# Attention context summed over normalised rows, with the value weights applied once at the end

## The chip, the cores and the metric

The kernel runs on one core of one Trainium2 chip. The metric is device microseconds (us) of one execution. The core has a matrix engine (TensorE, PE in the profile; its weight loads are listed as PEld), VectorE (DVE), ScalarE (ACT), GpSimd (POOL) and SyncE (SP, which here issues transfers). They run side by side and wait for one another on semaphores.

## The reference, cut to what matters

One layer of a graph network over 6250 nodes with 256 features and 100000 edges: a graph attention, a linear attention over all nodes ("mix"), and a mixture of experts. Only the mix is touched:

```python
xn = layernorm(x)                      # 6250 x 256
qkv = xn @ Wqkv                        # 256 x 768
q, k, v = split(qkv, 3)                # each 8 heads of 32
q = softmax(q, over the 32 of a head) * 32 ** -0.5
k = softmax(k, over the nodes)
context = einsum('bhnd,bhne->bhde', k, v)      # 32 x 32 per head
out = einsum('bhde,bhnd->bhne', context, q)    # then @ Wout, and a layernorm
```

## The kernel before

The program runs phases one after the other, with a barrier between the first and the rest: the node phase (normalisation and every projection of a node), tables of edges, the edge phase, a dense phase, the experts and the last sum. The change lies in `node_phase` alone, and nothing of the next phase is started before it ends.

**The node loop.** The nodes are cut into 50 tiles of 125 rows; two tiles make a group, with `j` 0 and 1. Everything is in fp32. Each engine has its own instruction list in a fixed order. For tile n, TensorE projects the turned normalised rows `xnT` in four products, each of two halves of the 256 features: `project(n, j, 0, ...)` gives graph q and k (512 columns, into `pqk`), 1 gives graph v and skip (512 columns, `pvs`), then the next tile's rows are turned (`turn`, L497, into `pT`), then 2 gives mix q and k (512 columns, `pmqk`) and 3 gives the mix values (256 columns, `pmv`). All four are L505. A product of the trace with its two halves is four matmul records.

VectorE takes `pqk` and `pvs` with a bias (L338 to L350), sums the exponentials of the previous tile (L328, L332), takes the maximum and the running maximum of `pmqk` (L356, L361), shifts the queries (L364), and in the first tile of a group also makes the statistics (L309, L314) and the normalised rows `xn` (L322) of the next group. ScalarE keeps `xnT` (L464), keeps the keys `kmix` (L473), takes the exponential of the queries (L475) and keeps the values in `vmix` (L477), which has a column of ones beside each 128 values. GpSimd makes the reciprocal roots, `xnb` and `qm`; SP issues loads and stores.

**After the loop.** The largest key of every column is found and spread over the rows (L526, L531, L535, and VectorE's L389 to L394). Then the context loop (`tiles`) goes over the 50 tiles with two buffers `ek`: VectorE subtracts the maximum (L399), which waits until the product of the tile before last has freed the buffer; ScalarE takes the exponential (L485); and TensorE adds one product for each half of the keys (L543) into `pcx`, 129 columns wide. The 129th column is the sum of the exponentials.

**The tail.** For both halves VectorE divides by the sum (L405, L406) and clears what is not of the same head (L408). TensorE turns the result (L551), VectorE copies it (L410), TensorE multiplies by the output weights (L555), and VectorE copies the product to `mixmat` (L412), which the dense phase uses.

Of the kernel before, what the change touches and what calls it, by code (L numbers as in the profile page):

```python
# [27 lines left out]
P = 125  # L28
# [145 lines left out]
def node_phase(nc, c, used, x, w, kv_d, s1_d, qm_d):  # L174


    with ExitStack() as ctx:
        def sb(name, shape, dt=F32):
            return ctx.enter_context(nc.sbuf_tensor("n_" + name, shape, dt))
# [13 lines left out]
        vmix = sb("vmix", [P, NT, KC, 129])  # L193
# [23 lines left out]
        cxT = sb("cxT", [128, KC, 128])  # L217
        pT = ps("pT")
# [13 lines left out]
        s_g = [sem(f"proj{g}_made") for g in range(4)]  # L232
# [7 lines left out]
        s_vm = sem("mixv_kept")  # L240
# [6 lines left out]
        s_ks, s_ek, s_cx = sem("key_shifted"), sem("key_exp"), sem("context_added")  # L247
        s_cn, s_cT, s_cTc = sem("ctx_scaled"), sem("ctx_product"), sem("ctx_kept")
# [55 lines left out]
        def _(dve):  # L304
# [11 lines left out]
            def normalise(g):  # L316
                dve.wait_ge(s_rstd, g.i + 1)
                if g.within(2, NGR):
                    dve.wait_ge(s_xnb, 2 * g.i - 2)
                    dve.wait_ge(s_T, 2 * g.i - 2)  # L320
                for j in range(2):
                    dve.tensor_scalar(xn[:, g.b, j, :], xt[:, g.b, j, :], mv[:, j, 0:1], rstd[:, j:j + 1],  # L322
                                      ALU.subtract, ALU.mult).then_inc(s_xn, 1)
# [80 lines left out]
            for cc in range(KC):  # L404
                cnt.chain(dve.reciprocal(rz[:, cc:cc + 1], pcx[cc][:, 128:129]))  # L405
                cnt.chain(dve.tensor_scalar(cxn[:, cc, :], pcx[cc][:, 0:128], rz[:, cc:cc + 1], MD ** -0.5,  # L406
                                            ALU.mult, ALU.mult))
                dve.tensor_tensor(cxn[:, cc, :], cxn[:, cc, :], headmask[:, :], ALU.mult).then_inc(s_cn, 1)  # L408
# [6 lines left out]
        def _(pool):  # L415
            pool.memset(power[:, 0, :], -0.5).then_inc(s_pw, 1)
            pool.memset(power[:, 1, :], EPS).then_inc(s_pw, 1)
            pool.memset(vmix[:, :, :, 128:129], 1.0).then_inc(s_one, 1)
# [41 lines left out]
        def _(act):  # L460
            def keep_turned(n, b):
                act.wait_ge(s_T, n + 1)
                wait(act, s_g[3], n - 1)
                act.activation(xnT[:, b, :, :], pT[:, 0:2 * P].rearrange("p (c n) -> p c n", c=KC),  # L464
                               ACT.Copy).then_inc(s_Tc, 1)

            def body(g):
                for j in range(2):
                    n = 2 * g.i + j
                    if j == 0 or g.within(0, NGR - 1):  # L470
                        keep_turned(n + 1, 1 - j)
                    act.wait_ge(s_eqr, n + 1)
                    act.activation(kmix[:, ds(n, 1), :].rearrange("p a d -> p (a d)"), pmqk[0:P, D:2 * D],  # L473
                                   ACT.Copy).then_inc(s_km, 1)
                    act.activation(eq[:, j, :], eq[:, j, :], ACT.Exp).then_inc(s_eq, 1)  # L475
                    act.wait_ge(s_g[3], n + 1)
                    act.activation(vmix[:, ds(n, 1), :, 0:128].rearrange("p a c d -> p (a c) d"),  # L477
                                   pmv[0:P, 0:D].rearrange("p (c d) -> p c d", c=KC), ACT.Copy).then_inc(s_vm, 1)
# [11 lines left out]
        def _(pe):  # L490
# [17 lines left out]
            def body(g):  # L508
                for j in range(2):
# [7 lines left out]
                    project(n, j, 3, pmv[0:P, 0:D], lambda cc: wm[:, cc, 2 * D:3 * D], [s_vm])  # L517
# [11 lines left out]
            pe.wait_ge(s_vm, NT)  # L529
# [8 lines left out]
            def context(k, b):  # L538
# [3 lines left out]
                for cc in range(KC):  # L542
                    m = pe.matmul(pcx[cc][:, 0:129], ek[:, b, cc * 128:(cc + 1) * 128],  # L543
                                  vmix[:, ds(n, 1), cc, :].rearrange("p a d -> p (a d)"),
                                  start=isinstance(k, int) and n == 0, stop=isinstance(k, int) and n == NT - 1)
                m.then_inc(s_cx, 1)

            tiles(pe, context)
            pe.wait_ge(s_cn, KC)
# [1536 lines left out]
```

## Time and profile before

| | us |
|---|---|
| three runs | 2729.37, 2730.16, 2726.41; median 2729.37 |
| the profiled execution, its own time | 2731.91 |
| its span, first to last instruction | 2730.2 |
| node loop, first normalised row to last value product | about 20 to 336 |
| context loop | 340.8 to 388.0 |
| tail of the node phase | 388.0 to 393.8 |

The median of the runs is 2.5 us below the profiled execution, and 1.7 us of that execution lie outside the span. [...]

### The profile page before, as it was taken

What the parts mean: (1) busy time and instruction counts of PE and PEld (TensorE: products, weight loads), DVE (VectorE), ACT (ScalarE), POOL (GpSimd) and SP (SyncE); (2) the same over time, 40 slices, a digit from 0 to 9 for tenths busy, and PEclk for the clock granted to TensorE, in tenths of its full rate; (3) what the DMA queues carried; (4) which work ended last, traced back from release to release, by engine and by line L of the source; (5) the groups of instructions that cost most, each with busy time, mean ns of one, the idle gap of its engine ahead of it and who ended that gap; (6) DMA issues with size and microseconds to landing.
All of it is one profiled execution on the core that took longest, in us unless ns stands there. A gap on an engine that the chain in (4) does not pass through costs nothing. (4 is left out here: it accounts for less than half of the span.)

```text
span 2730.2 us, 51332 instructions
## 1 busy us (share of the span) xinstructions
PE 2174.8 (80%) x9168; PEld 1496.5 (55%) x9169; DVE 2083.8 (76%) x6464; ACT 1314.6 (48%) x4776; POOL 1421.7 (52%) x1563
## 2 busy tenths in 40 slices
PE   7999956787887777877778778748999999388880
PEld 3555443555555555555555455527888887266660
DVE  4666534999999999999999999945888887444446
ACT  1222220577776677666777677753444443122220
POOL 2222202776666666666666666403777777244440
PEclk9999987899999999999999999979999999599995
DMA  3333303776666666666666666423221222233338
GB/s 103 104 102 104 96 24 101 236 231 195 192 195 200 198 193 191 195 197 201 194 191 194 205 199 200 137 85 110 70 76 58 75 70 63 62 96 97 100 84 288
DMA packets 196244, 390.09 MB, mean 143 GB/s; under 512 B 41501, under 2 KB 113453, under 8 KB 196065
## 3 DMA queue, kind: packets, MB, share of 16 engines
q0 software_dynamic: 97024, 259.51, 33.6%
q1 hardware_dynamic: 91026, 121.99, 14.2%
q10 hardware_dynamic: 8015, 6.92, 0.8%
q14 instruction: 154, 1.26, 0.1%
q8 instruction: 25, 0.41, 0.1%
HBM read 326.99 MB, written 61.11 MB: 142 GB/s over the span
## 5 line engine op out<-in xcount | busy, mean ns | idle before, releaser
L867 POOL DMA_INDIRECT e_kv<-kv_rows,e_idx x880 | 859.8, 977 | 499.9 <-ACT e_wv L1049 226.1
L1049 ACT ACTIVATE e_wv<-e_kv,e_ex 128x65 f32<-128x65 f32 x3520 | 871.7, 337 | 127.2 <-PE e_pa L1112 124.0
L1102 PE MATMUL e_pq<-slots,e_ohT 125*128 x1760 | 505.9, 412 | 64.1 <-DVE e_ohT L899 49.3
L1112 PE MATMUL e_pa<-e_wv,e_oh 128*125 128x260 f32 x1760 | 507.6, 412 | 14.2 <-ACT e_wv L1049 5.7
L1102 PEld LDWEIGHTS e_pq<-slots,e_ohT 125*128 125x128 f32 x1760 | 322.8, 198 | 213.6 <-issue 176.7
L911 DVE TENSOR_TENSOR e_prod<-e_pq,e_kv 128x512 f32<-128x512 f32 x440 | 297.7, 677 | 68.2 <-issue 49.3
L1112 PEld LDWEIGHTS e_pa<-e_wv,e_oh 128*125 128x125 f32 x1760 | 304.6, 193 | 78.8 <-ACT e_wv L1049 14.4
L917 DVE TENSOR_REDUCE e_score<-e_prod 128x8 f32<-128x512 f32 x440 | 297.3, 676 | 4.5 <-issue 1.0
L1811 POOL DMA_INDIRECT expert_rows<-m_y,m_dest x108 | 127.6, 1182 | 189.9 <-DVE m_y L1893 182.5
L932 DVE SCALAR_TENSOR_TENSOR slots<-slots,e_keep,e_pa 125x260 f32 x440 | 208.9, 475 | 15.6 <-PE e_pa L1112 9.2
L1665 PE MATMUL d_pffn<-d_W,d_fT 128*125 128x256 f32 x800 | 188.2, 384 | 0.0
L891 DVE TENSOR_TENSOR e_oh<-iota,e_row 128x250 f32<-128x250 f32 x440 | 177.8, 404 | 3.6 <-issue 2.8
L1691 PE MATMUL d_ph<-d_hT,d_W 128*128 128x250 f32 x800 | 173.1, 373 | 0.0
L899 DVE TENSOR_SCALAR e_ohT<-e_rb,lane 125x256 f32<-125x256 bf16 x440 | 159.9, 364 | 3.4 <-DMA e_rb<-step_rows 3.4
L1665 PEld LDWEIGHTS d_pffn<-d_W,d_fT 128*125 128x125 f32 x800 | 148.2, 190 | 20.5
L1691 PEld LDWEIGHTS d_ph<-d_hT,d_W 128*128 128x128 f32 x800 | 142.4, 189 | 26.9
L1346 POOL DMA_INDIRECT token_rows<-d_tok,d_idx x100 | 126.4, 1264 | 28.9 <-issue 25.7
L439 POOL TENSOR_TENSOR n_qm<-n_eq,n_hm 125x256 f32<-125x256 f32 x50 | 30.9, 617 | 205.7 <-DVE n_hm L332 205.7
L1621 ACT ACTIVATE d_fT<-d_ph,d_bf 128x250 f32<-128x250 f32 x200 | 94.0, 470 | 89.7 <-PE d_ph L1691 89.7
L1880 DVE TENSOR_TENSOR m_hid<-m_pu,x_be 125x256 f32<-125x256 f32 x108 | 45.9, 425 | 108.6 <-PE m_pu L1958 43.2
L1927 ACT ACTIVATE m_hid<-m_hid 125x256 f32<-125x256 f32 x108 | 45.0, 417 | 167.7 <-DVE m_hid L1880 167.7
L1958 PE MATMUL m_pu<-x_We,m_tkT 128*125 x432 | 119.5, 400 | 0.6 <-issue 0.6
(288 smaller groups left out, 3389.0 us busy)
## 6 DMA issues: line engine op xcount, KB each, us to landing
e_rb<-step_rows SPq DMA_DIRECT2D x55, 512.0 KB, 5.4
e_kv<-kv_rows,e_idx POOLq DMA_INDIRECT x880, 3.8
m_tk<-token_rows SPq DMA_DIRECT2D x108, 126.0 KB
kv_rows<-n_kv SPq DMA_DIRECT2D x50, 252.0 KB
f_ya<-expert_rows SPq DMA_DIRECT2D x25, 448.0 KB
n_xt<-in_x_dram SPq DMA_DIRECT2D x25, 250.0 KB
skip_rows<-n_s SPq DMA_DIRECT2D x50, 125.0 KB
mixq_rows<-n_qm SPq DMA_DIRECT2D x50, 125.0 KB
```

Of the source, the lines that this page charges most:

```text
L867: pool.indirect_dma_start(out=kv[:, k.ring, s, j, :], out_offset=None, in_=kv_d[:, :], in_offset=bass.IndirectOffsetOnAxis(ap=idx[:, k.rin ...
L891: dve.tensor_tensor(oh[:, s % OR, :, :], c.iota[0:EP, 0:P].unsqueeze(1).broadcast_to([EP, 2, P]), st.row[:, ds((k.c * SPC + s) * 2, 2)].un ...
L899: dve.tensor_scalar(ohT[:, s % OR, :, :], rb[0:P, k.ring, s, :].rearrange("p (j e) -> p j e", j=2), c.lane[0:P, 0:1], None, ALU.is_equal). ...
L911: dve.tensor_tensor(prod[:, :, :], pq[s % 2][0:EP, :].rearrange("p (j d) -> p j d", j=2), kv[:, k.ring, s, :, 0:D], ALU.mult).then_inc(S[" ...
L917: dve.tensor_reduce(score[:, k.ring, :, 2 * s:2 * s + 2].rearrange("p h j -> p j h"), prod[:, :, :].rearrange("p j (h d) -> p j h d", h=H) ...
L932: dve.scalar_tensor_tensor(slot, slot, st.keep[:, ds(q, 1)], pa[s % 2][0:P, 0:SLOT], ALU.mult, ALU.add).then_inc(S["added"], 1)
L1049: m = act.activation(w4[:, j, h, :], kv[:, k.ring, s, j, D + h * VH:D + (h + 1) * VH], ACT.Copy, scale=ex[:, k.ring, h, 2 * s + j:2 * s + ...
L1102: m = pe.matmul(pq[s % 2][0:EP, j * D:(j + 1) * D], ohT[:, s % OR, j, :], c.slots[:, ds(n + 1, 1), 0:D].rearrange("p a d -> p (a d)"), sta ...
L1112: m = pe.matmul(pa[s % 2][0:P, 0:SLOT], oh[:, s % OR, j, :], wv[:, k.place(s), j, :], start=j == 0, stop=j == 1)
L1665: x = pe.matmul(pffn[0:P, t * D:(t + 1) * D], fT[:, f, t * P:(t + 1) * P], W2[:, f, :], start=f == 0, stop=f == NF - 1)
L1691: x = pe.matmul(ph[f % 2][:, 0:2 * P], W1[:, cc, f * 128:(f + 1) * 128], hT[:, cc, :], start=cc == 0, stop=cc == KC - 1)
L1811: pool.indirect_dma_start(out=xp.y_d[:, :], out_offset=bass.IndirectOffsetOnAxis(ap=dest[:, t.place(TU):t.place(TU) + 1], axis=0), in_=y[: ...
```

## The change

The mix values are no longer projected in the node loop: `project(n, j, 3, ...)` is gone. ScalarE instead copies the normalised rows into `xk`, with one column of ones behind the 256 features. The context loop multiplies the exponentials with these rows, 257 columns instead of 129. In the tail, the two sums (128 x 256 each) are copied out of PSUM, turned in four 128 x 128 blocks, copied again, and multiplied by the value weights in four products of 128 columns; the division and the mask then read this product in `pvs`. This uses sum over n of k(n) (xn(n) Wv) = (sum over n of k(n) xn(n)) Wv.

```diff
-        vmix = sb("vmix", [P, NT, KC, 129])
+        xk = sb("xk", [P, NT, D + 1])
+        gx = wg[:, :, 0:D]
+        gxT = wg[:, :, D:2 * D].rearrange("p c (k n) -> p c k n", k=KC)
...
                 if g.within(2, NGR):
                     dve.wait_ge(s_xnb, 2 * g.i - 2)
                     dve.wait_ge(s_T, 2 * g.i - 2)
+                    dve.wait_ge(s_xk, 2 * g.i - 2)
...
             dve.wait_ge(s_cx, NT)
             for cc in range(KC):
-                cnt.chain(dve.reciprocal(rz[:, cc:cc + 1], pcx[cc][:, 128:129]))
-                cnt.chain(dve.tensor_scalar(cxn[:, cc, :], pcx[cc][:, 0:128], rz[:, cc:cc + 1], MD ** -0.5,
+                dve.tensor_copy(gx[:, cc, :], pcx[cc][:, 0:D]).then_inc(s_gx, 1)
+            for cc in range(KC):
+                cnt.chain(dve.reciprocal(rz[:, cc:cc + 1], pcx[cc][:, D:D + 1]))
+            dve.wait_ge(s_gT, 1)
+            dve.tensor_copy(gxT[:, :, :, :], pqk[:, :].rearrange("p (c k n) -> p c k n", c=KC, k=KC)).then_inc(s_gTc, 1)
+            dve.wait_ge(s_cv, 1)
+            for cc in range(KC):
+                cnt.chain(dve.tensor_scalar(cxn[:, cc, :], pvs[:, cc * 128:(cc + 1) * 128], rz[:, cc:cc + 1], MD ** -0.5,
                                             ALU.mult, ALU.mult))
...
-                wait(act, s_g[3], n - 1)
+                wait(act, s_g[2], n - 1)
...
-                    act.wait_ge(s_g[3], n + 1)
-                    act.activation(vmix[:, ds(n, 1), :, 0:128].rearrange("p a c d -> p (a c) d"),
-                                   pmv[0:P, 0:D].rearrange("p (c d) -> p c d", c=KC), ACT.Copy).then_inc(s_vm, 1)
+                    act.wait_ge(s_xn, n + 1)
+                    act.activation(xk[:, ds(n, 1), 0:D].rearrange("p a d -> p (a d)"), xn[:, g.b, j, :],
+                                   ACT.Copy).then_inc(s_xk, 1)
...
-                    project(n, j, 3, pmv[0:P, 0:D], lambda cc: wm[:, cc, 2 * D:3 * D], [s_vm])
...
-                    m = pe.matmul(pcx[cc][:, 0:129], ek[:, b, cc * 128:(cc + 1) * 128],
-                                  vmix[:, ds(n, 1), cc, :].rearrange("p a d -> p (a d)"),
+                    m = pe.matmul(pcx[cc][:, 0:D + 1], ek[:, b, cc * 128:(cc + 1) * 128],
+                                  xk[:, ds(n, 1), :].rearrange("p a d -> p (a d)"),
...
+            pe.wait_ge(s_xk, NT)
             tiles(pe, context)
+            for cc in range(KC):
+                pe.wait_ge(s_gx, cc + 1)
+                for k in range(KC):
+                    t = pe.transpose(pqk[:, (cc * KC + k) * 128:(cc * KC + k + 1) * 128], gx[:, cc, k * 128:(k + 1) * 128],
+                                     c.ident[:, :])
+            t.then_inc(s_gT, 1)
+            pe.wait_ge(s_gTc, 1)
+            for cc in range(KC):
+                for k in range(KC):
+                    m = pe.matmul(pvs[:, cc * 128:(cc + 1) * 128], gxT[:, cc, k, :],
+                                  wm[:, k, 2 * D + cc * 128:2 * D + (cc + 1) * 128], start=k == 0, stop=k == KC - 1)
+            m.then_inc(s_cv, 1)
```

## Rows read from the trace of the kernel before

**Rows 1.** The page: busy time and share of TensorE; granted clock in 40 slices.

```profile
PE 2174.8 (80%) x9168; PEld 1496.5 (55%) x9169; DVE 2083.8 (76%) x6464; ACT 1314.6 (48%) x4776; POOL 1421.7 (52%) x1563
...
PEclk9999987899999999999999999979999999599995
```

**Rows 2.** Windows: stretch, length, busy per engine (instructions), clock, DMA share, GB/s.

```profile
60.00:335.00 275.00, 275.00 (x795) 139.96 (x794) 170.58 (x544) 58.77 (x175) 75.50 (x129) 1.00 0.32 101
340.80:388.00 47.20, 36.10 (x200) 27.18 (x200) 20.40 (x48) 20.18 (x49) 0.00 (x0) 0.96 0.00 1
388.00:393.80 5.80, 2.76 (x6) 1.47 (x6) 2.65 (x8) 0.00 (x0) 0.00 (x0) 0.59 0.00 0
```

**Rows 3.** Groups by line, 0 to 420 us: count | busy us, mean ns | idle before.

```profile
L505 PE MATMUL n_pmv<-n_wm,n_xnT 128*125 128x256 f32 x200 | 51.3, 379 | 0.0
L543 PE MATMUL n_pcx<-n_vmix,n_ek 125*128 (+1 forms) x200 | 36.1, 307 | 12.6 <-ACT n_ek L485 11.7
L477 ACT ACTIVATE n_vmix<-n_pmv 125x256 f32 (+1 forms) x50 | 18.9, 377 | 0.0
```

**Rows 4.** Timeline of one tile of the node loop: start us, us, instruction.

```profile
202.12 0.38 PE L497 MATMUL n_pT<-ident,n_xn 125*128 125x125 f32 x2
...
202.54 0.38 ACT L464 ACTIVATE n_xnT<-n_pT 128x250 f32<-128x250 f32 x1 [2.34 <-PE n_pT L497]
...
204.06 1.03 PE L505 MATMUL n_pmv<-n_wm,n_xnT 128*125 128x256 f32 x4
...
204.92 1.88 PE L505 MATMUL n_pqk<-n_wg,n_xnT 128*125 128x512 f32 x4
...
205.27 0.74 DVE L322 TENSOR_SCALAR n_xn<-n_xt,n_mv,n_rstd 125x256 f32<-125x256 f32 x2
...
205.75 0.41 ACT L475 ACTIVATE n_eq<-n_eq 125x256 f32<-125x256 f32 x1
...
206.95 0.42 DVE L338 TENSOR_TENSOR slots<-n_pqk,n_bias 125x256 f32 x1 [0.94 <-PE n_pqk L505]
...
208.35 0.38 PE L497 MATMUL n_pT<-ident,n_xn 125*128 125x125 f32 x2
```

**Rows 5.** Timeline at the end of the node loop.

```profile
334.69 1.03 PE L505 MATMUL n_pmv<-n_wm,n_xnT 128*125 128x256 f32 x4
...
335.23 0.41 DVE L361 TENSOR_TENSOR n_rmax<-n_rmax,n_pmqk 125x256 f32<-125x256 f32 x1
...
335.70 0.43 PE L526 MATMUL n_pT<-ident,n_rmax 125*128 125x125 f32 x2
```

**Rows 6.** Timeline of two tiles of the context loop.

```profile
361.10 0.71 PE L543 MATMUL n_pcx<-n_vmix,n_ek 125*128 x4 [0.29 <-ACT n_ek L485]
...
361.98 0.42 DVE L399 TENSOR_TENSOR n_ek<-n_kmix,n_mb 125x256 f32<-125x256 f32 x1 [0.59 <-PE n_pcx L543]
362.43 0.42 ACT L485 ACTIVATE n_ek<-n_ek 125x256 f32<-125x256 f32 x1 [0.60 <-DVE n_ek L399]
...
362.98 0.52 PEld L543 LDWEIGHTS n_pcx<-n_vmix,n_ek 125*128 125x128 f32 x4 [0.49 <-issue]
```

**Rows 7.** Windows: the context loop soon after its start.

```profile
342.00:344.00 2.00, 1.70 (x8) 1.41 (x7) 0.62 (x2) 0.83 (x2) 0.00 (x0) 0.50 0.00 0
346.00:350.00 4.00, 3.04 (x18) 2.30 (x18) 1.94 (x5) 1.67 (x4) 0.00 (x0) 1.00 0.00 0
```

**Rows 8.** Timeline of the tail of the node phase.

```profile
388.03 0.17 DVE L405 RECIPROCAL n_rz<-n_pcx 128x1 f32<-128x1 f32 x1 [1.25 <-PE n_pcx L543]
388.23 0.35 DVE L406 TENSOR_SCALAR n_cxn<-n_pcx,n_rz 128x128 f32<-128x128 f32 x1
...
389.75 0.29 PEld L551 LDWEIGHTS n_pT<-ident,n_cxn 128*128 128x128 f32 x2 [1.96 <-DVE n_cxn L408]
389.76 0.69 PE L551 MATMUL n_pT<-ident,n_cxn 128*128 128x128 f32 x2 [1.77 <-DVE n_cxn L408]
390.48 0.42 DVE L410 COPY n_cxT<-n_pT 128x256 f32<-128x256 f32 x1 [0.78 <-PE n_pT L551]
390.96 1.36 PEld L555 LDWEIGHTS n_pqk<-n_wo,n_cxT 128*128 128x128 f32 x4 [0.92 <-DVE n_cxT L410]
390.96 2.08 PE L555 MATMUL n_pqk<-n_wo,n_cxT 128*128 128x256 f32 x4 [0.52 <-DVE n_cxT L410]
393.07 0.69 DVE L412 COPY mixmat<-n_pqk 128x512 f32<-128x512 f32 x1 [2.17 <-PE n_pqk L555]
```

More of the change, by code:

```diff
@@ L231, in node_phase @@
         s_Tc = sem("xnT_made")
-        s_g = [sem(f"proj{g}_made") for g in range(4)]
+        s_g = [sem(f"proj{g}_made") for g in range(3)]
         s_qk = sem("qk_taken")
@@ L239, in node_phase @@
         s_km = sem("mixk_kept")
-        s_vm = sem("mixv_kept")
+        s_xk = sem("xn_kept")
         s_rm = sem("rmax_made")
@@ L247, in node_phase @@
         s_ks, s_ek, s_cx = sem("key_shifted"), sem("key_exp"), sem("context_added")
+        s_gx, s_gT, s_gTc, s_cv = sem("gram_kept"), sem("gram_turned"), sem("gramT_kept"), sem("gram_v")
         s_cn, s_cT, s_cTc = sem("ctx_scaled"), sem("ctx_product"), sem("ctx_kept")
@@ L417, in _ @@
             pool.memset(power[:, 1, :], EPS).then_inc(s_pw, 1)
-            pool.memset(vmix[:, :, :, 128:129], 1.0).then_inc(s_one, 1)
+            pool.memset(xk[:, :, D:D + 1], 1.0).then_inc(s_one, 1)
             pool.wait_ge(s_pw, 2)
@@ L528, in _ @@
             pe.wait_ge(s_mdve, 1)
-            pe.wait_ge(s_vm, NT)
             for cc in range(KC):
```

## Prediction

> **What bounds the kernel now.** I read the page first, then windows, then the timeline of each stage that the diff touches. The page says only that TensorE is busy 80% of the whole and that its clock is mostly full [rows 1]. The share of the span that the diff touches is the node phase, which must end before anything else begins, so each microsecond of it counts in full if it lies on the path there.
>
> In the node loop the window of 275 us has TensorE busy for 275.00 us, clock 1.00, with VectorE at 170.58, ScalarE at 58.77 and transfers at 0.32 of the DMA engines [rows 2]. A busy TensorE need not be one at its peak, so I look at one tile: the turns of two successive tiles start at 202.12 and 208.35, 6.23 us apart, and in between every product starts where the one before stops issuing [rows 4]. TensorE bounds this loop, and what leaves its queue there leaves the time, as long as nobody else becomes late.
>
> In the context loop TensorE is busy 36.10 of 47.20 us and the others less than half [rows 2]. Nobody is full: it is a ring. A product starts at 361.10 and lasts 0.71; the shift that may reuse its buffer starts at 361.98, the exponential at 362.43, and the product of that buffer with its weight load at 362.98 [rows 6]. That is 1.88 us for two tiles, since two buffers go round; 25 turns of 1.88 are 47.0, the length of the loop. In the tail one engine always waits for the other.
>
> **Part 1, the value product leaves the node loop.** It starts at 204.06 and the next product at 204.92: 0.86 us of issue for its four passes of 256 columns, 0.214 each. The mean of 379 ns and the 1.03 us of the row include the end of the pipe, under which the next product already runs, so 51.3 us of busy time [rows 3] is not the price; 50 x 0.855 = 42.8 is. In the last tile it was not in anybody's way: it starts at 334.69, the running maximum ends at 335.64, and the turn that needs this maximum starts at 335.70 [rows 5], 0.15 after the value product has ended issuing. Without the product the turn waits for the maximum all the same. So 49 tiles save: 49 x 0.855 = -41.9 us.
>
> Is anyone late at 6.23 - 0.86 = 5.37 us per tile? The product of the next tile would start at 204.06; it needs `xnT`, which is kept at 202.92. VectorE ends `xn` at 206.01, and the q and k that it takes next would be ready at 206.95 - 0.86 = 206.09: 0.08 us of slack, in the first tile of each group only [rows 4]. If it comes a little late TensorE does not feel it, because `pqk` is wanted free again only a tile later. Over a window VectorE has 170.58 / 275 = 62% and would have 72% of the shorter one. The turn at 208.35 is the one that needs this `xn`: 2.34 us after 206.01, and 1.5 in the shorter tile. ScalarE, GpSimd and SP are emptier; the transfers' share goes from 0.32 to 0.37. The copy into `xk` replaces the copy of 377 ns [rows 3]. It reads SBUF as the exponential does, at 0.41 [rows 4], and no longer waits for a projection; the price is 0.03 us on an engine busy 21%, so nothing. If that cover were gone it would be 50 x 0.03 = 1.5 us. The new wait of VectorE on `xk` ahead of `xn` asks for tiles two groups back, whose copies ended about one tile before; behind it in VectorE's queue would stand the q and k of the next tile. I price it at nothing. The waits on the missing semaphores and a memset of 50 instead of 100 columns on GpSimd, which lies in the first 3 us under the loads, are nothing too.
>
> [...]
>
> **Part 2, 257 columns instead of 129 in the context loop.** The trace has no such product, so it is bounded by neighbours. From below nothing: if the four passes were bound by their loads, more columns would be free. They are now: 129 columns stream in half of 0.214, 0.107, while the loads of the group take 0.52 for four, 0.13 each [rows 6], and 3 x 0.13 + 0.307 [rows 3] gives the 0.70 seen. With 257 columns the columns are the longer: 3 x 0.214 + 0.379 = 1.02, the value product's 1.03 with one column more. So +0.32 per ring of two tiles, 25 x 0.32 = +8.0 us. From above: if in each ring the two products of 4 x (0.13 + 0.214) = 1.38 stood one after the other, TensorE itself would set 2.75 per ring, +0.87, +21.8 us. I take the lower since the value product has loads of the same size hidden. TensorE alone then wants 2 x 0.86 = 1.71 plus at most two first loads of 0.13, 1.97, and the ring is 2.20, so the ring stays the bound.
>
> The clock is 0.50 between 342 and 344 and 1.00 from 346 on [rows 7]; ahead of the loop TensorE has only the few small steps that spread the maximum. At that level the present tile is bound by loads and a little faster than it would be by columns; the new one takes the 2.08 us of the row with four passes of 256 columns at 0.50 [rows 8]. Some two tiles more of this kind cost +1.5 us (0 to 3). Sum of the part: +9.5 us.
>
> **Part 3, the tail.** Now it is 5.77 us: from 388.0 to 393.76 [rows 8]. New: two copies of 128x256 out of PSUM, of the kind of L410 at 0.42, overlapping to 0.8; the turns of the second half, a pair of 0.43 at full clock [rows 5] to 0.69 in the tail, to 1.3 or 1.55; the copy of 128x512, L412's 0.69, to 2.05 or 2.3; eight passes of 128 columns with eight loads, at full clock 7 x 0.13 + 0.307 = 1.2, at half 1.36 for four loads [rows 8] doubled, 2.7; to 3.3 or 5.1 with handovers. The two reciprocals (0.17 and a handover, 0.2 each) now lie under the turns: -0.4. So +2.9 at full clock, +4.7 at half. The clock reads 0.59 over the tail [rows 2], so I take +3.8. If the tail stayed at full clock altogether, the last product would also lose about 1.0: +1.5 is the lower end.
>
> **Sum.** -41.9 + 9.5 + 3.8 = -28.6 us, of which all lies on the path. On the profiled execution: 2731.9 - 28.6 = 2703.3; its time is 2.5 above the median of the runs, so 2700.8, say 2701. The phases behind only start earlier. Their clock also changes level in places [rows 1], which can move them by a microsecond or two.
>
> **Rivals.**
> First, a context loop bound by TensorE with loads exposed: 2.75 per ring. For it speaks that no row shows 257 columns with weights that come fresh from ScalarE; against it the hidden loads of the node loop. -41.9 + 21.8 + 1.5 + 3.8 = -14.8, 2714.6. Chance 0.07.
> Second, the node loop doesn't give its 0.86 in every tile, because VectorE's 0.08 us of slack in the first tile of a group runs out and TensorE ends up waiting for it. For it speaks that slack; against it the tile of distance between filling and freeing `pqk`. If one tile of two gains nothing, 24 x 0.855 = 20.5 are lost: -8.1, 2721. Chance 0.06.
> Third, slower than before: the clock stays at 0.50 through the whole context loop. Then two tiles take 2 x 2.08 = 4.16 if one is ended before the next starts, 2 x 1.71 = 3.42 if they follow without a gap; with the middle, 3.8, the loop takes 95 us, +48: -41.9 + 48 + 3.8 = +9.9, 2739. It decides from 3.63 us per ring on (47.2 + 41.9 - 3.8 + 5.5 = 90.8 over 25). For it speaks the 0.50 just after the start; against it that the present loop, with TensorE busy 3.04 of 4 us, came back to 1.00 and stayed [rows 7], and the new one keeps it busier. Chance 0.03.
> Fourth, more gain: the clock rises at once in the busier context loop, the tail stays at full clock, and later phases fall well: -41.9 + 7 + 1.5 - 2 = -35.4, 2694. Chance 0.06.
> That the change does nothing is excluded by the rows: the product is in the bounding queue.
>
> **How the numbers follow.** My forecast has 0.78, and its own range is -33 to -24. The range to be given reaches a bit into the first and the fourth: 2693 to 2709. I hold 0.2% (5.5 us) for what a measurement of this kernel can tell from no change. Faster: forecast, first, second and fourth, 0.96 (0.01 of the second ends nearer to zero): 0.95. Slower 0.03, less what ends within: 0.02. Within: 0.03.
>
> **What would show each step.** Turns 5.37 us apart in the node loop, TensorE busy in all of the window, no wait of TensorE on VectorE; a context ring of 2.2 us, product 1.03, its loop some 56 to 57 us long, with clock 1.00 after a few microseconds; a tail of 8.5 to 10.5 us. The node phase should end near 365 instead of 393.8. The prediction is wrong if the turns stay more than 5.5 us apart, if the ring is above 2.4, or if the edge phase behind takes another time than before by over 3 us.

## The result: 2709.8 us, 17.5 us less than before

Beside the kernel before on the same chip (2727.89 us, 2725.12 to 2730.16), the changed kernel took **2709.81 us** (median of 4 runs, 2707.54 to 2713.73). The ratio is **0.9936**, with a 95% interval of [0.9918, 0.9953]. By this ratio it is 17.5 us less, between 12.8 and 22.4 (the two medians lie 18.1 apart). The forecast of 28.6 us less lies outside this interval, and 2709.8 is 0.8 us above the range that was given. The profiled execution took 2710.32 us, its span 2708.6; that is 21.6 less than the profiled execution of the kernel before, so the two traces show more of the gain than the medians do.

**Where the time went, by stage.** Each number is read from one profiled execution. "Tables" is what lies between the node phase and the first gather, "edge" runs from the first gather by indices to the first instruction of the dense phase, "dense" from there to the first expert.

| stage, us | before | after | forecast |
|---|---|---|---|
| start of the context loop | 340.82 | 298.62 (-42.2) | -41.9 |
| context loop | 47.17 | 59.41 (+12.2) | +9.5 |
| tail of the node phase | 5.77 | 8.66 (+2.9) | +3.8 |
| end of the node phase | 393.8 | 366.7 (-27.1) | -28.6 |
| tables of edges | 59.2 | 59.6 (+0.4) | only earlier |
| edge phase | 1356.8 | 1361.1 (+4.3) | only earlier |
| dense phase | 538.0 | 538.8 (+0.8) | only earlier |
| experts and rest | 382.4 | 382.4 | only earlier |

The stage that the diff touches gives back nearly what was forecast; the changed kernel loses part of it in a phase whose code the diff doesn't touch.

The page of the changed kernel, busy time and granted clock (TensorE's, as a share of full speed; the traces have it at 1.00 or 0.50, and a stretch in between saw both), against [rows 1]:

```profile
PE 2151.3 (79%) x8980; PEld 1464.7 (54%) x8981; DVE 2083.8 (77%) x6467; ACT 1315.7 (49%) x4776; POOL 1422.3 (53%) x1563
...
PEclk9999976999999999999999999979999999699995
```

VectorE has as much work as before and TensorE 23.5 us less. The clock line looks as before, apart from the fall at the context loop, which comes earlier.

Windows of the changed kernel (columns as in [rows 2]): the node loop, the first microseconds of the context loop, the whole of it, and the tail.

```profile
60.00:290.00 230.00, 229.91 (x597) 102.43 (x596) 161.99 (x530) 58.68 (x171) 72.85 (x126) 1.00 0.33 118
...
300.00:302.00 2.00, 2.00 (x6) 1.52 (x5) 0.42 (x1) 0.42 (x1) 0.00 (x0) 0.50 0.00 0
...
298.60:358.00 59.40, 55.54 (x200) 36.14 (x200) 20.41 (x48) 20.19 (x49) 0.00 (x0) 0.95 0.00 1
...
358.00:366.70 8.70, 4.72 (x19) 2.83 (x18) 4.00 (x11) 0.00 (x0) 0.00 (x0) 0.76 0.00 0
```

TensorE is still busy for all of the node loop, so it remains the bound there. In the context loop it is now busy 55.5 of 59.4 us. That looks like a bound, but the next view and the kernel with four buffers (below) show that it is still a ring.

Timeline of the changed kernel: three product starts of the node loop, then one ring of the context loop, against [rows 4] and [rows 6].

```profile
285.62 1.88 PE L515 MATMUL n_pmqk<-n_wm,n_xnT 128*125 128x512 f32 x4
287.34 1.88 PE L515 MATMUL n_pqk<-n_wg,n_xnT 128*125 128x512 f32 x4
289.06 1.88 PE L515 MATMUL n_pvs<-n_wg,n_xnT 128*125 128x512 f32 x4
...
352.50 2.00 PE L551 MATMUL n_pcx<-n_xk,n_ek 125*128 x8 [0.31 <-ACT n_ek L495]
...
353.79 0.42 DVE L403 TENSOR_TENSOR n_ek<-n_kmix,n_mb 125x256 f32<-125x256 f32 x1 [1.03 <-PE n_pcx L551]
354.25 0.42 ACT L495 ACTIVATE n_ek<-n_ek 125x256 f32<-125x256 f32 x1 [1.04 <-DVE n_ek L403]
354.80 1.60 PEld L551 LDWEIGHTS n_pcx<-n_xk,n_ek 125*128 125x128 f32 x8 [0.70 <-issue]
```

The wide products follow each other at 1.72 us without a gap. A ring of two context tiles goes from 352.50 to 354.80, 2.30 us. From the start of a product to the shift that may reuse its buffer it takes 1.29 us, where it took 0.88 [rows 6]. From the shift to the next product's weight load it is 1.01, as before (1.00). The whole lengthening sits in the product. One by one, the four passes of such a product start 0.32, 0.22 and 0.22 us apart and the last takes 0.38; in the kernel before it was 0.21, 0.11, 0.11 and 0.27 (product at 361.10). In both the first pass behind a gap takes 0.10 more than the next ones, and each pass has become 0.10 longer.

The tail of the changed kernel (timeline), against [rows 8]:

```profile
358.07 0.76 DVE L409 COPY n_wg<-n_pcx 128x256 f32<-128x256 f32 x2 [1.67 <-PE n_pcx L551]
358.55 0.77 PE L561 MATMUL n_pqk<-ident,n_wg 128*128 128x128 f32 x4 [0.52 <-DVE n_wg L409]
359.42 0.69 DVE L413 COPY n_wg<-n_pqk 128x512 f32<-128x512 f32 x1 [0.32 <-PE n_pqk L561]
360.17 1.16 PE L567 MATMUL n_pvs<-n_wm,n_wg 128*128 128x128 f32 x8 [0.85 <-DVE n_wg L413]
361.37 0.35 DVE L416 TENSOR_SCALAR n_cxn<-n_pvs,n_rz 128x128 f32<-128x128 f32 x1 [1.25 <-PE n_pvs L567]
...
363.89 2.08 PE L576 MATMUL n_pqk<-n_wo,n_cxT 128*128 128x256 f32 x4 [0.52 <-DVE n_cxT L420]
366.00 0.69 DVE L422 COPY mixmat<-n_pqk 128x512 f32<-128x512 f32 x1 [2.17 <-PE n_pqk L576]
```

The eight passes of the value product took 1.16 us, the price written down for full clock (1.2). The last product still pays 2.08, since the clock had fallen by then.

Now the edge phase. One step of it on VectorE and the gathers of it on GpSimd, as groups (count, shortest/median/longest in ns, start of the first and the last), of the kernel before:

```profile
L932 DVE SCALAR_TENSOR_TENSOR slots<-slots,e_keep,e_pa x440: 465/476/486, 507.9 to 1809.0; 125x260 f32 x147
...
L867 POOL DMA_INDIRECT e_kv<-kv_rows,e_idx x880: 941/947/1300, 453.0 to 1754.3; - x176
```

and of the changed kernel:

```profile
L953 DVE SCALAR_TENSOR_TENSOR slots<-slots,e_keep,e_pa x440: 465/473/486, 481.5 to 1786.6; 125x260 f32 x147
...
L888 POOL DMA_INDIRECT e_kv<-kv_rows,e_idx x880: 940/947/1308, 426.3 to 1732.2; - x176
```

The same 440 steps, of the same duration, lie 1301.1 us apart before (1809.0 - 507.9) and 1305.1 after. No instruction is longer; there is more between them. The experiments ask why.

### The profile page after: what moved, and what is told of

It reads as the page before. It is cut to its first block and busy times, and to the rows that moved or that the text cites. A ratio compares the mean times of both kernels' runs of the same rounds, so it can differ in the third digit from the quotient of the medians.

```text
span 2708.6 us, 50916 instructions
## 1 busy us (share of the span) xinstructions
PE 2151.3 (79%) x8980; PEld 1464.7 (54%) x8981; DVE 2083.8 (77%) x6467; ACT 1315.7 (49%) x4776; POOL 1422.3 (53%) x1563
## 5 line engine op out<-in xcount | busy, mean ns | idle before, releaser
L1712 PEld LDWEIGHTS d_ph<-d_hT,d_W 128*128 128x128 f32 x800 | 142.8, 190 | 27.2
```

What stands on the lines that cost most here:

```text
L1712: x = pe.matmul(ph[f % 2][:, 0:2 * P], W1[:, cc, f * 128:(f + 1) * 128], hT[:, cc, :], start=cc == 0, stop=cc == KC - 1)
```

## Experiments

All kernels are compared with the kernel before on the same chip. Where stage lengths are quoted they are of one execution each, and single executions of one kernel differ in total, from the shortest to the longest, by 3 to 13 us (the kernel before by 9 to 17 in its longer series). So a theory is judged by ratios first, and one stage length of one execution settles little by itself.

### The new loop alone, with the old context
```
- m = pe.matmul(pcx[cc][:, 0:D + 1], ek[...], xk[:, ds(n, 1), :]...
+ m = pe.matmul(pcx[cc][:, 0:129], ek[...], xk[:, ds(n, 1), cc * 128:cc * 128 + 129]...
```
and the tail is that of the kernel before. This kernel leaves out the value weights, so its context is not that of the values; only its time is of use.

> The changed node loop alone: no value product, rows kept in xk; the context loop reads 129 of the columns of xk per half and the tail is that of the kernel before, so the context is not that of the values (this part of the computation is changed). My first theory (each part costs what its own stretch shows, and the phases behind lose something of their own): node loop 42.2 shorter than before, context loop 47.2 and tail 5.8 as before, so the node phase ends 42 us earlier than before, near 352; the run is then about 42 less a loss of 4 to 9 us behind: 2690 to 2694. Rival (nothing is lost behind, the changed kernel lost more in its own node phase than its profile shows): 2686, 42 below before.

Measured: 2692.07 us (2688.93 to 2692.76), ratio 0.9858 [0.984, 0.9876], -38.8 us. The context loop starts at 300.45, lasts 47.96, the tail 5.47; the node phase ends at 353.9. The group of its context products:

```profile
L545 PE MATMUL n_pcx<-n_xk,n_ek 125*128 (+1 forms) x200 | 37.1, 315 | 12.4 <-ACT n_ek L489 11.2
```

So the removed product alone ends the node phase 39.9 us earlier (42 had been expected), and the wider context and longer tail are what takes some back: 353.9 against 366.7. Its edge phase takes 1357.2, about as before. The 4 to 9 us that the expectation wanted lost behind the node phase are not lost here: what lengthens the edge phase seems to have come in with the context or the tail, not with the loop.

### Is it TensorE's instruction list?
The change shortens TensorE's list; 115 instructions were assumed. Counted by the records of the two traces it is 123 (60 weight loads, 60 passes, 3 others). This kernel is the changed one with 115 waits that are always met, ahead of the loop:
```
+ for _ in range(115): pe.wait_ge(s_one, 1)
```

> The changed kernel with 115 waits, all already satisfied or hidden under the first load, at the head of TensorE's instruction list, so that TensorE's code of the later phases lies about where it lay before. Theory (the 5 to 9 us lost behind the node phase come from where TensorE's code of the long edge loop lies, seen as longer stalls at each turn of that loop): the edge phase goes from 1360 back to about 1356 us and the time from 2710 to 2701 to 2705. Rival (start time of the phase, or VectorE's code, or chance): edge phase 1360, 2710 within 2 us.

Measured: 2712.26 us, 0.9931 [0.9913, 0.9949], edge phase 1361.2: no different from the changed kernel. The trace has only 58 records more on TensorE, since two waits share one instruction, so this kernel doesn't reach the old length. Later kernels (below) decide it.

### Is it the time at which the edge phase starts?
The changed kernel with a pause at the end of the node phase:
```
+ dve.wait_ge(s_ek, NT)
+ dve.memset(kmix[:, :, :], 0.0)
+ dve.memset(xk[:, :, :], 0.0)
```

> The changed kernel with a pause of about 27 us (two large memsets on VectorE) at the end of the node phase, so that the edge phase starts near 453 us as before. Theory (where the code lies sets the loss): edge phase 1360 as in the changed kernel, time 2710 + 27 = 2737. Rival (the moment at which the later phases start sets it): edge phase 1356, time 2728 to 2732, that of before.

Measured: 2737.53 us (12 runs), 1.0029 [1.0018, 1.004]. The pause took 27 us and the first gather starts at 453.3, as in the kernel before (453.0). Still the kernel is 8 us slower than before. The start alone is not the reason: what is lost behind the node phase is lost also when that phase ends as late as before. Where it is lost is less clear. In the profiled execution (2741.67 us, 4 above the median) the edge phase took 1358.9, 2.1 more than before and not the 1360 of the expectation, and the dense phase 546.0, 8.0 more. The pause also adds two instructions to VectorE's list.

### A ring of four buffers
```
- ek = sb("ek", [P, 2, D])
+ ek = sb("ek", [P, 4, D])
...
- wait(dve, s_cx, n - 1 ...)
+ wait(dve, s_cx, n - 3 ...)
```
with the context loop unrolled by four tiles on all three engines.

> The changed kernel with four buffers ek in the context loop instead of two. Theory (the context loop is a ring: shift, exponential, product of 1.1 us, with two buffers): with four buffers TensorE itself bounds it, 4 passes of 0.214 to 0.24 per tile, so the loop goes from 59.3 to 44 to 50 us and the time by 10 to 15 down, to 2695 to 2700. Rival (each product of 257 columns itself needs 1.15 us of TensorE, loads exposed, so TensorE was the bound already): the loop stays at 57 to 59 and the time at 2710.

Measured: 2696.88 us, 0.9875 [0.9854, 0.9896]. The context loop takes 46.59 instead of 59.41. A window of it:

```profile
310.00:345.00 35.00, 35.00 (x163) 30.51 (x161) 16.05 (x38) 15.82 (x38) 0.00 (x0) 1.00 0.00 0
```

Busy 35.00 of 35.00: only now is TensorE the bound. The two buffers were it, as the forecast had it. The 163 records are 40.75 products, 0.86 us each: 0.21 us for a pass of 257 columns with its fresh weights, the lower price of the forecast, and not the 0.34 of the first rival. The weight loads, busy 30.51 us, lie in the same 35.00 in which the passes leave no gap, as their 139.96 did in the 275.00 of the node loop [rows 2]: they are hidden under passes. The dense phase, however, took 547.6 here; VectorE's list is 15 instructions longer than before in this kernel, since its loop is unrolled further.

### VectorE's instruction list
The waits and copies of the change lengthen VectorE's list ahead of the edge phase by 7 instructions (the two traces have 14784 and 14791 VectorE records). Put there alone, in the kernel **before**, in the first microseconds, where VectorE waits for the loads:
```
+ for _ in range(14): dve.wait_ge(s_one, 1)
```

> The kernel before with 7 more instructions at the head of VectorE's list (waits that are already satisfied, under the first load), as many as the change adds there ahead of the edge phase. Theory (the loss of some 8 us behind the node phase comes from where VectorE's code lies): node phase unchanged to 394, behind it 5 to 9 us more, so 2735 to 2738 against 2729 for the kernel before. Rival (it does not come from VectorE's code, or is a spread between executions): ratio 1.000 within 0.001, and the phases behind take what the other kernels' profiles show, 2277 to 2286 from the first gather to the end, by chance.

The timeline of this kernel, at the first statistics behind the added waits:

```profile
13.35 0.75 DVE L309 BATCH_NORM_STATS2 n_st<-n_xt 125x6 f32<-125x256 f32 x2 [9.78 <-DMA n_xt<-in_x_dram]
```

VectorE stands 9.78 us for the first rows there, so seven instructions that wait for nothing cost no time in their own place. Measured all the same: **2740.7 us, 1.0038 [1.0024, 1.0052]**, 7 to 14 us more. In the profiled execution, one of the shorter (2737.86), the node phase ends at 393.1 as before and the edge phase takes 1361.9, 5.1 more than before and as long as after. Its step:

```profile
L934 DVE SCALAR_TENSOR_TENSOR slots<-slots,e_keep,e_pa x440: 465/473/486, 507.2 to 1812.8; 125x260 f32 x147
```

The first step starts within 0.7 us of where it did, the last 1305.6 us later instead of 1301.1. Nothing of the change is in this kernel but the length of one engine's list.

### Semaphores
The kernel before with three more semaphores, which shift the numbers of the others:
```
+ spare = [sem(f"spare{k}") for k in range(3)]
```

> The kernel before with three more semaphores in the node phase, never used, as many as the change adds, so that the later phases get other ones. Theory (which semaphores the later phases get matters): 5 to 9 us slower than before. Rival (it does not): ratio 1.000 within 0.001; the profile is then a second look at the kernel before and shows how far its edge phase (1356.8) and its dense and expert phases (859.9) move by themselves; I expect up to 5 us in each.

Measured: 2729.93 us, 0.9998 [0.9989, 1.0008], edge 1356.7. The semaphores make no difference that can be seen here.

### More of both lists
The changed kernel with 25 more VectorE instructions (32 over the kernel before), and the same with 115 more on TensorE, which brings that list to within 8 of its old length:
```
+ for _ in range(50): dve.wait_ge(s_one, 1)
```
```
+ for _ in range(230): pe.wait_ge(s_one, 1)
```

> [...]
### The change with VectorE's list as it was
```
- dve.wait_ge(s_xk, 2 * g.i - 2)
- dve.memset(headmask[:, :], 0.0).then_inc(s_zero, 1)
- dve.wait_ge(s_zero, 1)
- for k in range(128 // MD):
-     dve.memset(headmask[k * MD:(k + 1) * MD, ...], 1.0)
+ for _ in range(2): dve.wait_ge(s_one, 1)
```
The mask is written by GpSimd instead, and the copy into `xk` stands ahead of ScalarE's other work of the tile, so that the wait can go.

> The changed kernel with VectorE's list brought back to the length before ahead of the edge phase: the wait on xk is dropped (ScalarE copies into xk earlier in its list, ahead of what VectorE waits for anyway), and the mask of heads is set on GpSimd instead of VectorE. Theory (7 more instructions of VectorE ahead of the edge phase cost some 8 us behind the node phase): edge phase 1356 to 1357.5 instead of 1361, and the time 5 to 9 us below the 2710 of the changed kernel, 2701 to 2705, ratio to before 0.990 to 0.992. Rival (the three kernels with 7 more had a long edge phase by chance): edge phase 1361, ratio 0.9935.

Measured: **2702.66 us** (2700.44 to 2706.86), **0.99 [0.9883, 0.9917]**, -28 us, about the sum of the forecast. The node phase ends at 366.5, as in the changed kernel (366.7): nothing was won there. The edge phase takes 1355.6. Its step:

```profile
L955 DVE SCALAR_TENSOR_TENSOR slots<-slots,e_keep,e_pa x440: 465/476/487, 481.0 to 1780.7; 125x260 f32 x147
```

1299.7 us from the first step to the last. By the ratios, adding the seven costs 0.38% and this kernel gains 0.36% on the changed one, 10 us each. The interval of the first is 7 to 14 us; those of the changed kernel and of this one just fail to meet (0.9918 and 0.9917), and this one is less clean, since the mask and the copy into `xk` have moved too. Of the 10 us the traces show 5.1 and 5.5 in the edge phase. Between the changed kernel and this one another 5.0 lie in the experts and the rest (382.4 and 377.4), but that stage takes 377 to 384 in all the kernels, and 377.8 in one whose later VectorE instructions lie where they did before (128 more, below), so these 5.0 can't be put down to the seven. TensorE's list is here as short as in the changed kernel and was untouched in the kernel with seven more: it is out as the cause in both.

### 15 and 128 instructions
The kernel before again, with 30 and with 256 waits in place of the 14.

> The kernel before with 15 more instructions at the head of VectorE's list. Theory (where VectorE's loops lie in its list sets how long the later phases take, each phase in its own way): the edge phase 1355 as in both kernels with 15 more so far, the dense phase 547 to 551 instead of 538, as in those two; time 2734 to 2740, against 2730. Rival (the long dense phase of those two came from their shorter node phase or other edits): dense 538 to 540, time 2728 to 2730.

> [...]
```profile
L934 DVE SCALAR_TENSOR_TENSOR slots<-slots,e_keep,e_pa x440: 465/475/486, 507.7 to 1809.2; 125x260 f32 x147
```

1301.5 us, against 1301.1 before.

The 15 full turns of the edge loop can be laid over each other (489 VectorE records in each; from the first to the last of them 72.86 us in the kernel before, 73.13 with seven more, 73.08 after, 72.76 with the list as before). The differences aren't spread out: at a few places 0.28 to 0.36 us are lost or won at once. In the kernel before they lie near records 66, 194, 322 and 450, in those with seven more near 59, 187 and 315: 128 apart, and moved by seven. With 128 more every place agrees with the kernel before within 0.06 us. A transfer queue of the page has packets that start behind such places; it has 154, of 8.2 KB each:

```profile
q14 instruction: 154, 1.26, 0.1%
```

The packets of this queue (8192 bytes each in the traces) can be laid beside the turns, from one branch back of VectorE (L591 in the kernel before) to the next. There are six in each turn (in the kernel before and in the changed one, each with four buffers alone, one turn has a seventh). In the first full turn of the kernel before the branch starts at 612.80 us and the packets at 614.58, 617.92, 625.06, 644.87, 663.85 and 683.02. The first two start 1.0 to 1.3 and 3.8 to 4.2 us behind the branch in every kernel (medians). The other four move with VectorE's list. The record at which they start, counted from the branch, median of the 15 turns of each trace:

| VectorE instructions added | packets start at record |
|---|---|
| 0 (kernel before; also the change with the list as before, within 1) | 74, 209, 333, 468 |
| 7 (kernel before with seven) | 66, 198, 328, 452 |
| 15 (kernel before with fifteen) | 57, 193, 321, 444 |
| 32 (changed kernel with 25) | 49, 173, 307, 426 |
| 128 (kernel before with 128) | 74, 209, 333, 468 |

In these kernels and the changed one each packet starts 0.5 to 4.0 us behind one of the places 128 records apart (66, 194, 322 and 450, less the number added, but unmoved with 128 more). That this queue brings VectorE's instructions in blocks of 128 is my reading of these rows; no view names what a packet carries. What stays open is the delay itself: the packet starts after it, so it is not what the engine waits for there, and no view shows what is. Why such a place costs more in one part of the loop than in another stays open, and so does the kernel with 15: it is slower as a whole, yet its profiled execution, the fastest of its seven, had an edge phase of only 1353.9.

### The clock at the start of the context
Two products whose results nobody reads, between the turn of the maximum and the context (changed kernel):
```
+ for cc in range(KC):
+     pe.matmul(pcx[cc][0:P, :], xnT[:, 1, cc, :], wm[:, cc, 0:2 * D], start=True, stop=True)
```
These lines stand at two places: behind the turn of the maximum, and behind the small product that spreads it over the rows.

> The changed kernel with two idle products of TensorE (four passes of 512 columns each, into the PSUM that the context clears) between the small steps that spread the largest key. Theory (6.8 us of the context loop run at clock 0.50 because TensorE had little to do just before it, which costs about 3 us): clock 1.00 from the loop's start, the loop 56.0 to 57.5 instead of 59.4, at the price of up to 1 us ahead of it; time 2707 to 2709. Rival (the clock falls all the same, or the products delay the chain by what they gain): 2710 to 2712.

A window of its context loop:

```profile
299.40:356.50 57.10, 53.73 (x201) 33.88 (x199) 20.43 (x49) 19.97 (x48) 0.00 (x0) 1.00 0.00 0
```

The clock is 1.00 throughout, where the changed kernel had 0.50 for 6.8 us from 297.6 on; the loop takes 57.06 instead of 59.41, the tail 7.46 instead of 8.66, and the loop starts 0.76 later, 0.54 of it already at the last wide product ahead of it. The whole, 2711.87 us, 0.9929 [0.9915, 0.9943], doesn't tell this from the changed kernel: 3 us of the stage are less than the spread.

### Everything together
First: four buffers, the two products of the last experiment, the mask on GpSimd, and VectorE's list padded to 15 more than before. Beside it, the ring of four alone in the kernel before.

> Changed kernel, four buffers ek, the idle products, the copy into xk earlier, the mask on GpSimd, and VectorE's list padded to the length that gave the shortest edge phase (15 more than before). By the sum of the parts: node phase ends near 350, edge phase 1355; time 2688 to 2692. Rival (the place of VectorE's code is not a matter of this one number): edge phase 1358 to 1362, 2693 to 2697.

> The kernel before with four buffers ek. Theory (its context loop is a ring of 1.88 us for two tiles, and TensorE needs 0.52 us a tile): the loop goes from 47.2 to 26 to 30 us, the time down by 18 to 20, less what its 8 more instructions of VectorE cost behind (up to 9): 2711 to 2720. So the value product's removal is worth less on top of it: with four buffers 129 columns cost 26 to 30 us and 257 cost 46.6, 17 to 20 us apart instead of 12. Rival (the loop is not a ring): 47 and no change.

Measured: 2696.18 us, 0.9866 [0.9849, 0.9882], and 2715.13 us, 0.9941 [0.9927, 0.9955]. The first has a context loop of 43.57 us, 16 less than the changed kernel, and the edge phase of 1355.0 that was expected. Yet it misses the 2688 to 2692 of its theory and is no faster than four buffers alone (2696.88, where VectorE's list is 15 longer too): its node phase ends 3.0 us earlier than there, its dense phase takes 550.6, 3.0 longer. The window of the context loop in the second:

```profile
339.60:366.80 27.20, 27.10 (x200) 25.88 (x200) 19.97 (x48) 20.06 (x49) 0.00 (x0) 0.90 0.00 1
```

TensorE busy 27.1 of 27.2: with enough buffers 129 columns take 27.1 us and 257 take 46.6, or 43.6 with the unread products ahead. Between two passes of 129 columns lie 0.11 us here too, with no gap in the queue. In the kernel before a deeper ring alone shortens the loop by 20.1 us (47.2 to 27.1), and the whole by 16; its phases behind are longer (edge 1359.9, dense 543.0).

Then three buffers, whose loop adds fewer instructions, with the fills of `ones` and `kv` moved to GpSimd as well; VectorE's list is 1 longer than before:
```
- ek = sb("ek", [P, 2, D])
+ ek = sb("ek", [P, 3, D])
...
- dve.memset(ones[:, :], 1.0)
- dve.memset(kv[:, :, D:ROW], 1.0)
+ pool.memset(ones[:, :], 1.0).then_inc(s_zero, 1)
+ pool.memset(kv[:, :, D:ROW], 1.0).then_inc(s_zero, 1)
```

> The changed kernel with three buffers ek, the two idle products of TensorE ahead of the context loop, the copy into xk earlier, and the mask and two fills on GpSimd, so that VectorE's list ahead of the edge phase is 1 instruction longer than before. Theory (VectorE's list sets the rest): node phase ends near 350, edge phase 1356 to 1357.5, dense 538 to 541, time 2685 to 2690. Rival (a short node phase or more buffers lengthen the dense phase): dense 545 or more, time 2693 to 2697.

Measured: **2686.78 us** (2685.0 to 2687.98), **0.9842 [0.9828, 0.9855]**, -43 us, the fastest kernel of the study. Windows of its context loop and tail:

```profile
299.20:342.80 43.60, 43.60 (x201) 37.73 (x199) 19.98 (x47) 19.92 (x49) 0.00 (x0) 1.00 0.00 0
342.80:350.80 8.00, 4.04 (x19) 2.39 (x18) 3.89 (x11) 0.00 (x0) 0.00 (x0) 0.88 0.00 0
```

All of its theory came true. Three buffers are enough (43.57, as with four). Edge 1356.0, dense 538.4: a short node phase isn't what lengthens the phases behind.

The edge phases by the number of VectorE instructions added ahead of them, all kernels:

| added | edge phase, us | dense phase, us |
|---|---|---|
| 0 | 1356.8, 1356.7, 1355.6 | 538.0, 537.7, 539.9 |
| 1 | 1356.0 | 538.4 |
| 3 | 1357.2 | 540.5 |
| 7 | 1361.1, 1361.2, 1361.9, 1360.1 | 538.8, 540.7, 539.7, 539.8 |
| 8 (kernel before, four buffers), 9 (pause) | 1359.9, 1358.9 | 543.0, 546.0 |
| 15 | 1354.8, 1355.0, 1353.9 | 547.6, 550.6, 542.6 |
| 32 | 1365.2, 1362.8 | 540.2, 538.5 |
| 128 | 1357.9 | 540.9 |

Kernels with the same number agree within 2.4 us in the edge phase, whatever else they change. In the dense phase the numbers 8, 9 and 15 stand out. There the length goes with the time that the clock spends at 0.50: 71 to 82 us of it in the kernels of 538 to 541, 83 to 95 in those of 543 to 551. Whether waits bring the clock down there or the low clock makes the phase long isn't settled. The edge phase doesn't follow its time at 0.50: 114 us of it in the kernel before (1356.8), 90 with three more semaphores (1356.7), 96 with seven more instructions (1361.9).

## Why the forecast was wrong

**Part 1, the node loop: right.** -42.2 against -41.9. The wide products follow each other at 1.72 us, TensorE was busy 229.91 of 230, and the first tile's 0.08 us of slack cost nothing. The second rival is out.

**Part 2, the context loop: the ring was right, its price short by 2.7.** In the ring the product start to the next shift grew by 0.41 (0.88 to 1.29), not by 0.32. The mis-sized term is the present product. I read 0.52 us for its four loads as 0.13 each and called 129 columns bound by their loads. The passes start 0.11 apart, in the ring and with four buffers, about half of the 0.21 to 0.22 of 257 columns, and each of the four grows by 0.10. (Their loads start 0.11 apart too, so the rows don't tell whether loads or columns set the 0.11.) My 3 x 0.13 + 0.307 met the measured 0.70 only because its means held the 0.10 more of the first pass behind a gap; the new product, put together from the node loop's passes, left that out (1.02, where it takes 1.13). 25 x 0.41 = 10.2. The rest, 12.2 - 10.2 = 2.0, goes with the clock at 0.50 for 6.8 us (before 3.4): the first two turns of the ring took 3.22 and 3.42 us, the later ones 2.29. The kernel that never had it there gains 2.35. I had put 1.5 for it. The first rival, loads exposed, is out: 0.21 us a pass where TensorE is full, with loads busy 30.51 us inside the same 35.00. The third, the clock low throughout, is out too, and so is the fourth: the clock didn't rise at once, nor did the later phases fall.

**Part 3, the tail: 2.9 against 3.8.** The clock held 1.00 up to 362.4, so the middle products went at the full-clock price (1.16 for eight), and only the last was at 0.50 (2.08).

These three sum to -27.1, beside -28.6.

**The step that failed** is the sentence "all lies on the path ... the phases behind only start earlier". They took longer: in the two traces 5.5 us, 4.3 of them in the edge phase, and by the ratio some 10 us behind a node phase that ended 27.1 earlier. The 4 us between these two are a matter of which execution was profiled (the kernel before was caught 4.0 us above its median, the changed one 0.5), and no stage can be named for them. The cause is neither the early start (the pause brings it back to the old time and the loss stays), nor semaphores, nor TensorE's list, but seven instructions more in VectorE's list ahead of the edge loop. Two kernels show it from both sides: the seven alone cost 0.38% [0.24, 0.52] in the kernel before, and the change without them reaches 0.990, about the -28 us of the sum. How a place in the list delays the engine is not shown. I had priced the added waits of VectorE at nothing because each is met when it is reached. That was right where they stand and left out what they move behind them. The prediction did name an edge phase off by over 3 us as what would make it wrong; it had no mechanism for it, and the sign couldn't have been told without one: in the profiled executions 15 more left the edge phase 2 to 3 us shorter and 32 more left it 6 to 8 longer. That 2709.8 fell so close to the stated range, 0.8 us outside, is no merit of the sum: the range had been stretched towards the first rival, which did not happen.

**What it is worth.** The arithmetic of the change is a gain here because TensorE bounds the node loop and the context is a ring with room. If the ring is opened up (which is a gain of its own), 257 columns cost 19.5 us over 129 (46.6 against 27.1, four buffers in both) instead of 12. The best kernel then still gains more with the change (0.9842) than the ring alone gives without it (0.9941), though the two differ in VectorE's list as well.

## What to carry to other kernels

Work taken out of the engine that is busy without a gap comes back at its issue time (0.86 us a tile, not the 1.03 of its record); work added inside a ring of buffers costs its whole latency at every turn until the ring is deeper (here 0.41 us in each of 25 turns with two buffers; with three or four TensorE had no gap), so look at the buffers before pricing the columns. A product behind a gap is priced from the starts of its own passes, not from mean durations of another one. An edit to a kernel of long loops also moves every later instruction of the same engine: when a phase that wasn't touched changes by a few tenths of a per cent, compare the instruction counts ahead of it, and put back the old count before judging the edit. In this kernel, effects of up to 0.4% belonged to no edit until that had been done.

## What was unexpected of the hardware

- Seven instructions without work, hidden under an idle time of 9.78 us, made the kernel slower by 0.38%; 5.1 us of it show in an edge phase that begins some 440 us later. 128 of them didn't (+0.04% [-0.05, 0.13]). The differences sit at places of the list 128 instructions apart, 0.28 to 0.36 us each, and 8.2 KB packets of a transfer queue follow behind the same places.
- A TensorE stage with 55.5 of 59.4 us busy was not bound by TensorE: with four buffers the same products took 46.6. The busy time of the records holds the ends of the pipe (0.38 us a pass, where passes start 0.22 apart), as long as nothing runs behind them.
- With the shorter tiles (5.37 us) stores begin to hold back engines that aren't on the path. In the kernel before GpSimd's 205.7 us of idle time ahead of `n_qm` all ended on VectorE, and VectorE had 0.0 ahead of this `n_kv`. Groups of the changed kernel, 0 to 400 us (count | busy, mean ns | idle before, and what ended it):

```profile
L449 POOL TENSOR_TENSOR n_qm<-n_eq,n_hm 125x256 f32<-125x256 f32 x50 | 30.8, 617 | 176.8 <-DMA mixq_rows<-n_qm 92.0 <-DVE n_hm L336 84.8
...
L345 DVE TENSOR_TENSOR n_kv<-n_pqk,n_bias 125x256 f32<-125x256 f32 x50 | 20.9, 418 | 14.3 <-DMA kv_rows<-n_kv 14.3
```

GpSimd waits 92.0 us for the stores of `mixq_rows` and VectorE 14.3 for those of `kv_rows`. Neither reached TensorE, which was busy 229.91 of 230 us of the node loop; a next cut of the node loop may meet them, which no run here shows.
